# A graph network with slice attention: node features are projected before the neighbour sum, and the last layer's list of work is rebuilt

## What was changed

The segment sum is linear, so `sum(val * (x @ W)[col])` and `(sum(val * x[col])) @ W` are the same. Now each table holds rows that are already projected. The first pass normalises, transposes, multiplies by W0 and scales by `cinv`; each plain layer sums, applies the bias and ReLU in transposed form, and multiplies by the next layer's W; the last layer only sums. `dinv` of the receiving node goes into `pick` (as `slot_dinv`) and into `own_scale`. In the last layer:

- `own` is added by DVE from SBUF, not by a transpose on PE; both biases enter PSUM through a matmul with the constant `bias_pick`;
- the logits stay in PSUM (two banks), where the maximum and the exponentials read them;
- the normalisation is done by ACT, with `shift` made by DVE;
- `xn` has a 257th column of ones, so that the token products also give the sum of the slice weights, and POOL's `add_weights` goes;
- the division comes one step after the exponentials and the token products two; gathers are issued ten tiles ahead into eight buffers.

```diff
-        layer_norm_pass(nc, x, tables[0], NT, LAST, D, minus_half, eps, cinv, sb, sem)
+        project_first(nc, x, tables[0], dict(..., w=gw_sb[:, 0, :, :], cinv=cinv), sb, ps, sem)
...
# project_first, PE (new)
+                    for j in range(in_pair(t, p)):
+                        for f in range(FC):
+                            last = nc.tensor.transpose(ps_T[p][:, j, part], xn[:, t.slot(B), 2 * p + j, part],
+                                                       k["ident"][:])
...
+                    for j in range(in_pair(t, p)):
+                        for f in range(FC):
+                            last = nc.tensor.matmul(ps_out[p][:, j, :], xnT[:, p, j, f * P:(f + 1) * P],
+                                                    k["w"][:, f, :], start=(f == 0), stop=(f == FC - 1))
...
+                for t in steps(pe, -1, NG, B, end=NG, ahead=1):
+                    for p in range(PAIRS):
+                        at(t, 1, lambda u: turn(u, p))
+                        at(t, 0, lambda u: project(u, p))
...
# project_first, ACT (new): copy of the transposes, then the scaling by cinv
+                    nc.scalar.activation(xnT[:, p, 0:m, :], ps_T[p][:, 0:m, :], ACT.Copy).then_inc(turned_copied, 1)
...
+                        last = nc.scalar.activation(y[:, b, 2 * p + j, :], ps_out[p][:, j, :], ACT.Copy,
+                                                    scale=cinv[:, bass.ds(n, 1)])
...
# graph_layer (the plain layers)
+                for t in steps(pe, -2, NT, G, end=NT, ahead=2, buffers=G):
+                    at(t, 2, aggregate)
+                    at(t, 0, project)
...
+                    V.scalar_tensor_tensor(pick[:, b, :], iota[:, :P], k["slot_node"][:, bass.ds(t.n, 1)],
+                                           k["slot_dinv"][:, bass.ds(t.n, 1)].to_broadcast([P, P]), ALU.is_equal,
+                                           ALU.mult).then_inc(picks, 1)
...
+                        last = nc.scalar.activation(hT[:, q, part], ps_sum[q][:, part], ACT.Relu,
+                                                    bias=k["bT"][:, f:f + 1])
...
# last_layer, PE
-                    for f in range(FC):
-                        part = slice(f * P, (f + 1) * P)
-                        nc.tensor.matmul(ps_sum[b][:, part], scaled_own[:, q, part], ident[:], is_transpose=True,
-                                         start=True, stop=False)
-                        if f == 0:
-                            pe.wait_ge(others_in[o], t.uses(G) * 16 + 16)
-                        last = nc.tensor.matmul(ps_sum[b][:, part], others[o][:, part], pick[:, q, :],
-                                                start=False, stop=True)
+                    nc.tensor.matmul(ps_sum[b], k["bias_pick"][:], k["gb_parts"][:], start=True, stop=False)
+                    pe.wait_ge(picks, t.n + 1)
+                    pe.wait_ge(others_in[o], t.uses(G) * 16 + 16)
+                    nc.tensor.matmul(ps_sum[b], pick[:, q, :], others[o][:], start=False, stop=True).then_inc(sums, 1)
...
+                    nc.tensor.matmul(ps_log[b], k["bias_pick"][:], k["blog_parts"][:], start=True, stop=False)
...
-                        at(t, 1, turn)
-                        at(t, 4, aggregate)
-                        at(t, 3, project)
-                        at(t, 1, logits)
-                        at(t, -1, tokens)
+                for t in steps(pe, -4, NT + 2, G, end=NT, behind=2, ahead=4, buffers=G):
+                    at(t, 1, turn)
+                    at(t, 4, aggregate)
+                    at(t, -2, tokens)
+                    at(t, 1, logits)
...
# last_layer, DVE
-                        at(t, 2, with_bias)
-                        at(t, 0, add_bias)
-                        at(t, 0, maximum)
-                        at(t, 2, residual)
-                        at(t, 2, statistics)
-                        at(t, 1, turned_low)
-                        at(t, 2, mean_and_variance)
-                        at(t, -1, invert_sums)
-                        at(t, 5, pick_others)
-                        at(t, 4, sums_low)
-                        at(t, -1, divide)
-                        at(t, 2, normalise)
+                    at(t, 0, maximum)
+                    at(t, -1, invert_sums)
+                    at(t, 1, turned_low)
+                    at(t, -1, divide)
+                    at(t, 2, shift_of_mean)
+                    at(t, 3, add_own)
+                    at(t, 3, residual)
+                    at(t, 3, statistics)
+                    at(t, 5, pick_others)
+                    at(t, 3, mean_and_variance)
...
# last_layer, ACT
-                        at(t, 1, copy_turned)
-                        at(t, 4, copy_sums)
-                        at(t, 5, lambda u: scale_own(act, scale, u))
-                        at(t, 0, exponentials)
+                    at(t, 1, copy_turned)
+                    at(t, 0, exponentials)
+                    at(t, 2, normalise)
...
# last_layer, POOL
-                            at(t, 6, gather)
-                            at(t, 2, deviation)
-                            at(t, -1, add_weights)
+                        at(t, 10, gather)
+                        at(t, 3, deviation)
```

More of the change, by code:

```diff
@@ L877, in layer_norm_pass @@
         eps_t = sb("ln_eps", [P, T], c=c)
+        ps_T = [ps(f"ln_psT{i}", [P, 2, D], c) for i in range(PAIRS)]
+        ps_out = [ps(f"ln_ps_out{i}", [P, 2, D], c) for i in range(PAIRS)]
         cleared = sem("ln_cleared", c)
@@ L894, in _, with load @@
             def _(sp):
-                sp.wait_ge(cleared, 1)
-                for t in steps(sp, 0, NG, B, ahead=0):
+                sp.wait_ge(cleared, 2)
+                def load(t):
                     b = t.slot(B)
                     if t.reused(B):
-                        sp.wait_ge(y_done, t.plus(1 - B).n)
+                        sp.wait_ge(xn_done, t.plus(1 - B).n)
                     if t.g is not None or t.at < NG - 1:
@@ L905, in _ @@
                             sp.dma_start(xin[0:n, b, j, :], x[r0:r0 + n, :]).then_inc(x_in[b], 16)
+                for t in steps(sp, 0, NG, B):
+                    load(t)
             @block.gpsimd
@@ L959, in _ @@
                     else:
-                        r0, k = t.at * T * P, tiles(t)
-                        act.dma_start(to[r0:r0 + k * P, :].rearrange("(j p) n -> p j n", p=P),
-                                      y[:, b, 0:k, :]).then_inc(y_out[b], 16)
+                        r0, m = t.at * T * P, tiles(t)
+                        act.dma_start(to[r0:r0 + m * P, :].rearrange("(j p) n -> p j n", p=P),
+                                      y[:, b, 0:m, :]).then_inc(y_out[b], 16)
+                for t in steps(act, -1, NG + 1, B, end=NG, behind=1, ahead=1):
+                    for p in range(PAIRS):
+                        if p == 1:
+                            at(t, -1, store)
+                        at(t, 1, lambda u: copy_turned(u, p))
+                        at(t, 0, lambda u: scale_out(u, p))
                 for b in range(B):
@@ L1095, in layer @@
         pick = sb("pick", [P, B, P], c=c)
-        sumT = [sb(f"sumT_{part}", [P, 2, D], FP32R if fused else FP32, c)
-                for part in (("high", "low") if fused else ("all",))]
-        z = sb("z", [P, 2, D], c=c)
+        hT = sb("hT", [P, B, D], c=c)
         y = sb("y", [P, B, D], c=c)
-        ps_sum = [ps(f"ps_sum{l}_{i}", [P, D], c=c) for i in range(2)]
+        ps_sum = [ps(f"ps_sum{l}_{i}", [P, D], c=c) for i in range(B)]
         ps_out = [ps(f"ps_out{l}_{i}", [P, D], c=c) for i in range(2)]
@@ L1173, in load_own, with store_y @@
                         sp.wait_ge(own_scaled, t.plus(1 - B).n)
+                    sp.dma_start(own[:, b, :], tile_rows(k["table"], t)).then_inc(own_in[b], 16)
+                def store_y(t):
+                    b = t.slot(B)
+                    sp.wait_ge(y_done, t.n + 1)
+                    sp.dma_start(tile_rows(k["after"], t), y[:, b, :]).then_inc(y_out[b], 16)
+                for t in steps(sp, -6, NT, B, end=NT, ahead=6):
+                    at(t, 6, load_own)
+                    at(t, 0, store_y)
@@ new lines, in _, with program @@
+                for b in range(B):
+                    sp.wait_ge(y_out[b], 16 * (-(-(NT - b) // B)))
+            @block.gpsimd
+            def _(pool):
+                over = flagged(pool, k["overflow_i"])
+                for i in range(G):
+                    nc.gpsimd.memset(others[i][:], 0.0).then_inc(cleared, 1)
+                pool.wait_ge(cleared, G)
+                set_out_rows = row_setter(nc, pool, row, k["slot_row"], row_made, NT, c.passed)
+                def program(source):
+                    for t in steps(pool, 0, NT, RING, buffers=RING):
+                        b, r = t.slot(G), t.slot(RING)
+                        if t.reused(G):
+                            wait_apart(pool, sums, t.plus(1 - G).n, c.passed)
+                        if t.at % ROWS == 0:
```

(147 more changed lines are left out.)

436 lines of the change are left out of this document (207 added, 229 removed).

## What the kernel has to compute

```python
x = x + gnn(layernorm(x))            # x: 50000 x 256
x = x + ffn(layernorm(x))

def gnn(x):                          # 3 layers, 12,500 random edges
    for W, b in ((W0, b0), (W1, b1), (W2, b2)):
        val = dinv[row] * cinv[col]  # degree weights, self edges included
        h = x @ W                    # 256 x 256
        x = relu(segment_sum(val[:, None] * h[col], row) + b)

def ffn(x):                          # 8 heads of 64
    s = softmax((x_mid @ W_slice + b_slice) / temp)      # x_mid = x @ W_x + b_x
    token = einsum('bhnc,bhng->bhgc', x @ W_fx + b_fx, s) / (s.sum(nodes) + 1e-5)
    o = softmax((token @ W_q) @ (token @ W_k).T * scale) @ (token @ W_v)
    return spread(o, s) @ W_out + b_out
```

## Where the time went without the edit

| | |
|---|---|
| time, median of 3 runs | 5693.95 us (5690.72 to 5697.7) |
| profiled execution | 5662.2 us |
| its span | 5660.4 us |
| granted PE clock, mean | 0.957 |
| PE busy | 4941.6 us (87%) |
| DVE busy | 4554.1 us (80%) |
| POOL busy | 3182.6 us (56%) |
| ACT busy | 3036.3 us (54%) |

### Profiler output for the unedited kernel

One profiled execution on the slowest core, in us unless ns is written; L12 is line 12 of the kernel. 1 busy time (PEld: TensorE's weight loads), 2 busy tenths in 40 slices (PEclk: granted clock), 3 DMA queues, 4 the chain that ended last, 5 costly groups with the idle time before them and its releaser, 6 DMA issues. The chain is left out here.

```text
span 5660.4 us, 153854 instructions
## 1 busy us (share of the span) xinstructions
PE 4941.6 (87%) x30148; PEld 3923.9 (69%) x30148; DVE 4554.1 (80%) x13641; ACT 3036.3 (54%) x10957; POOL 3182.6 (56%) x5235
## 2 busy tenths in 40 slices
PE   5999977760069998999989999999999999799999
PEld 2444432220058887888878888888888888599999
DVE  5999986659966665666679999999999999577777
ACT  3777753330034444444458887778777777333333
POOL 3666658874466665666657776667666766200000
PEclk9999989995589999999999999999999999799999
DMA  0000002219966665767744444444444444288888
GB/s 26 0 0 0 0 18 59 60 45 326 332 207 204 202 204 175 206 203 203 204 152 155 154 154 139 142 138 152 138 138 138 144 139 138 85 285 287 285 286 270
DMA packets 787874, 875.93 MB, mean 155 GB/s; under 512 B 102664, under 2 KB 655649, under 8 KB 787828
## 3 DMA queue, kind: packets, MB, share of 16 engines
q1 hardware_dynamic: 679908, 747.01, 41.6%
q0 software_dynamic: 56304, 77.18, 5.5%
q10 hardware_dynamic: 51616, 51.26, 2.6%
HBM read 592.86 MB, written 358.90 MB: 168 GB/s over the span
## 5 line engine op out<-in xcount | busy, mean ns | idle before, releaser
L1248 POOL DMA_INDIRECT others<-features,row x1173 | 1213.4, 1034 | 775.9 <-POOL row L1238 483.7
L1486 ACT ACTIVATE ex<-lg,nmx 128x64 f32<-128x64 f32 x3128 | 1039.2, 336 | 1.4 <-DVE nmx L1412 1.4
L1278 PE MATMUL ps_sum<-ident,scaled_own 128*128 128x128 f32 x2346 | 656.9, 280 | 378.7 <-DVE scaled_own L1163 361.6
L1282 PE MATMUL ps_sum<-pick,others 128*128 128x128 f32 x4692 | 857.0, 278 | 10.7 <-DMA others<-features,row 10.7
L1356 DVE SCALAR_TENSOR_TENSOR z<-ps_out,dinv,gb_sb 128x256 f32<-128x256 f32 x1173 | 564.6, 481 | 369.9 <-PE ps_out L1297 360.0
L1297 PE MATMUL ps_out<-gw_sb,sumT_all 128*128 128x256 f32 x3128 | 806.3, 380 | 0.0
L1282 PEld LDWEIGHTS ps_sum<-pick,others 128*128 128x128 f32 x4692 | 722.4, 194 | 35.6 <-DMA others<-features,row 11.6
L1469 ACT ACTIVATE y<-z,cinv 128x256 f32<-128x256 f32 x782 | 397.3, 508 | 649.3 <-DVE z L1356 643.1
L1322 PE MATMUL ps_tok<-xn,w 128*128 128x256 f32 x3128 | 739.3, 379 | 1.5 <-DVE w L1426 1.5
L1278 PEld LDWEIGHTS ps_sum<-ident,scaled_own 128*128 128x128 f32 x2346 | 333.0, 142 | 510.6 <-DVE scaled_own L1163 449.2
L1322 PEld LDWEIGHTS ps_tok<-xn,w 128*128 128x128 f32 x3128 | 591.4, 190 | 95.9 <-DVE w L1426 2.3
(11 more groups left out here) (266 smaller groups left out, 12709.5 us busy)
## 6 DMA issues: line engine op xcount, KB each, us to landing
own<-features SPq DMA_DIRECT2D x1173, 128.0 KB
features<-y SPq DMA_DIRECT2D x782, 128.0 KB
slice_weights<-w SPq DMA_DIRECT2D x391, 256.0 KB, 2.1
o_w<-slice_weights SPq DMA_DIRECT2D x195, 512.0 KB
x_rows<-y SPq DMA_DIRECT2D x391, 128.0 KB
xres<-in_x SPq DMA_DIRECT2D x390, 128.0 KB
o_x<-x_rows SPq DMA_DIRECT2D x195, 256.0 KB
out<-o_o SPq DMA_DIRECT2D x195, 256.0 KB
```

What stands on the lines that cost most here:

```text
L1248: nc.gpsimd.indirect_dma_start(out=others[b][:], out_offset=None, in_=source[0:NT * P, :], in_offset=bass.IndirectOffsetOnAxis(ap=row[:, r ...
L1278: nc.tensor.matmul(ps_sum[b][:, part], scaled_own[:, q, part], ident[:], is_transpose=True, start=True, stop=False)
L1282: last = nc.tensor.matmul(ps_sum[b][:, part], others[o][:, part], pick[:, q, :], start=False, stop=True)
L1486: nc.scalar.activation(ex[:, b, part], lg[:, b, part], ACT.Exp, bias=nmx[:, b, h:h + 1], accum_out=tot[:, b, h:h + 1]).then_inc(exp_done, 1)
```

## Forecast, written ahead of the run

The prediction took DVE's in-order list to pace the last layer before, and PE after. Its terms were 5,694 - 345 (last layer) + 135 (first pass) + 10 (slot values) = 5,494; it forecast 5,490 us, range 5,410 to 5,590.

## On the chip

The edit saved 4.4% of the run time.

The changed kernel takes 5435.44 us (median of 4 runs, 5433.91 to 5435.91), the kernel before 5692.34 us (4 runs, 5663.83 to 5697.7). The ratio is 0.9558, with a 95% interval of 0.9526 to 0.959: 257 us faster. The profiled executions are 226 us apart (spans of 5660.4 and 5434.1 us), because the kernel before varies by far more than the other: its median in the three sets of runs of this study was 5692, 5610 and 5667 us, while the changed kernel's four runs, all in the first set, lie within 2 us. The reason for that is part of what follows. In the second set three of the seven runs of the kernel before, the ones above 5675 us, count as disturbed and are left out, so that 5610 us is the median of the other four.

The account below looks back on a forecast made before the run.

Parts of the forecast that it names:

- DVE's in-order list paces it and PE is close behind: Last graph layer, kernel before: DVE busy 95%, PE 97% falling to 94%, at 4.90 then 5.18 us a tile.
- PE sets the pace at about 4.2 us, minus 345: Last graph layer after the change: PE work falls from 4.74 to 4.1 us a tile, layer 1,650 us in all.
- the later steps: Last graph layer: condition named for PE setting the pace at about 4.2 us a tile, with no size of its own.
- The first projection bounds its pass by PE at 1.13 us a tile, plus 135: Normalisation pass: DMA-bound at 0.78 us a tile, 305 us; with the projection moved in, PE-bound, some 440 us.
- The two middle layers stay: Two middle graph layers: ten PE instructions a tile kept at 98% busy, so no change in time.
- Keeping the slot values costs perhaps 10 us: Cost of keeping the slot values, entered in the sum as plus 10 us.
- The way to a slower kernel: Last layer: loop through ACT holds tiles near 5.0 us, returning only 40 us against 160 lost: 5,820 us; slower 0.05.

## Looking back

### Why the prediction was right, and where it missed

The time lies in the stated range, 55 us under the forecast of 5,490 us; the gain was 257 us against 204 forecast.

**The main cause.** The last layer went from 1986 to 1646 us, 340 us less, and a tile of it from 4.90 to 5.18 us down to 4.13 us, for two reasons that the runs part. First, POOL's running sum of the slice weights no longer collides with DVE. With that add alone left out of the kernel before, its last layer took 1852.6 us, a steady 4.68 us a tile, and the profiled span fell from 5660.4 to 5525.7 us; with the add alone put back into the changed kernel the time rose from 5435 to 5589 us. Second, with the add gone PE is the limit (100% busy at 4.68 us), and it has less to do: no projection, no transposes of the own rows. That is the step from 4.68 to 4.13 us, 0.55 times 391 = 215 us. It needed the lighter DVE list too: without the add and with 0.44 us less PE work, but with DVE's old list, the kernel before stopped at 4.58 us a tile and 5494 us. And it needed the later token products, as told below. The first pass, which now also multiplies by W0, pays 127 us back. The other parts of the rebuilt layer (the normalisation on ACT, the logits left in PSUM, the gathers ten tiles ahead) were not taken back one by one.

**"DVE's in-order list paces it and PE is close behind".** Right in its order, incomplete in its cause. The prediction took DVE's 95% busy share for work. Part of it was waiting inside an operation: the normalisation took 0.41 us in 278 tiles and 1.36 us in the 113 where it started just after POOL's add, 107 us in all. In those tiles DVE also waited some 0.47 us for POOL's `rstd` (one over the deviation), which had started together with DVE's 512-wide product `w` and took 1.11 us instead of 0.57. The prediction wrote that POOL drops the add, and gave it no term in the sum. This was its missed step: the add was worth 134 us of the last layer in the traces, and between 83 and 165 us against the medians of the unsteady kernel before (5610 to 5692 us, against 5527). The total came out near all the same, because both ends of the sum were taken from the trace of the kernel before: the tile as it was, and PE's work as what is left. The held time lay between them unseen. So the number does not test the cause: for the changed kernel with the add put back the same sum would have stood, and that kernel took 5589 us.

The Trainium skill, "GPSIMD Engine Reference", section "Key points", says that POOL shares its SBUF interfaces with DVE, with contention for DVE instructions in a 2-port mode or with two SBUF inputs. The traces agree for operations with two SBUF inputs: with the add put back into the changed kernel `w` took 1.27 us in the mean, 0.68 without it. `z`, which takes one input from PSUM, kept its 0.48 us in the kernel before although it ran from 4205.22 us, inside an add that lasted from 4205.06 to 4206.44. The normalisation, the operation that was held in the kernel before, has one SBUF tensor as input; by that sentence it ran in a 2-port mode, which no trace here shows.

**"PE sets the pace at about 4.2 us, minus 345".** Right: 4.13 us in the steady windows, 4.21 over the whole layer, and minus 340. That PE is the limit is shown by three more bias matmuls a tile, which cost 265 us where 270 were worked out. The sum took 4.74 us of PE work for the old tile and 0.65 off; with the add left out, the old tile showed 4.68 us with PE full, and 0.55 came off. DVE's work a tile was put at 3.5 to 3.8 us and measured 3.44. The prediction named "the later steps" as a condition and gave them no price. It is 167 us: with the token products one step behind and after the logits, as before the change, PE waited between the transposes and the logits and the kernel took 5602 us.

**"The first projection bounds its pass by PE at 1.13 us a tile, plus 135".** Right in mechanism, a little high: 1.08 us a tile with PE always busy, plus 127 us. The 0.12 us for each of the four pick matmuls taken off was rather low.

**"The two middle layers stay".** Off by 19 us. They keep ten PE instructions a tile, but run at 1.59 instead of 1.62 us, as PE's busy share went from 98% to 99.6%: the projection is taken two tiles behind the sum instead of one, with four sum buffers, and the small waits are gone. Which of these does it was not tried.

**"Keeping the slot values costs perhaps 10 us".** The first pass starts 3.5 us later in this pair of traces. It starts at 1269 to 1273 us in the four traces of the kernel before and its variants, at 1272 to 1274 us in the four of the changed kernel, so that some 2 us are its price.

**The way to a slower kernel**, that the loop through ACT holds a tile near 5.0 us, did not come about: ACT is busy for 406 of 500 us, 3.35 us of a tile's 4.13, and no matmul of the changed layer is shown waiting for it.

Of the 53 us between the forecast gain (204) and the measured one (257), 31 are the difference between medians (257) and profiled spans (226): the kernel before was profiled in an execution 30 us faster than its median. The sum of the prediction's terms was 200 us, so 26 us remain stage by stage: 19 more in the middle layers, 8 less paid in the first pass and 6.5 less for the slot values, against 5 less gained in the last layer and 3 lost behind it.

### What to carry to other kernels

An operation whose mean time is above what its size asks for should be looked at one by one: min, median and max, and what the other engines do beside the long ones. A two-input elementwise operation on POOL is not free because POOL is half idle: here it held DVE operations until it ended, and with the normalisation moved to ACT it held the next ones on DVE, `w` and `shift`. When work is taken off the engine that seems close to the limit and nothing comes of it, as with PE in the kernel before, such a collision and the order of the steps are the next things to test.

### What the runs showed of the hardware that was not expected

- A DVE operation of one element a lane (`shift`, 0.15 us alone) was held for 1.23 us by a POOL add of 512 elements a lane. It works the other way too: POOL's add grew from 1.26 to 1.67 us when it started during DVE's `w`, and POOL's `rstd` of one element a lane from 0.57 to 1.11 us when it started with it.
- Less work on PE made the kernel before slower, 5723 against 5610 us in the same set of runs; 158 instead of 113 normalisations met POOL's add.
- The kernel before changes its rhythm within one execution (43 tiles in 200 us with no normalisation held, then 38 to 41 with 5 to 20 held), and its times went from 5588 to 5698 us in three sets of runs; without the add four runs lay within 3 us.
